# Quantile aggregation over graph neighbours on eight cores: high list slots of several tiles packed into one gather group, and every weighted sum on TensorE

## The chip, the cores and the metric

The kernel runs on the 8 cores of one Trainium2 chip, one graph of the batch on each core, and no core talks to another. The metric is the device time of the slowest core, in microseconds; the time of a kernel is the median of its runs. In the text PE is TensorE, DVE VectorE, ACT ScalarE, POOL GpSimd and SP the engine that issues DMAs.

## The reference

Each graph has 1024 nodes with 64 channels and a sparse symmetric adjacency matrix (a node has about four neighbours, the largest a dozen). Per node: normalise and clip the features, thin out the neighbours of nodes of degree over 10, and take over the neighbours left (and the node itself), channel by channel, a weighted sum of three interpolated quantiles; then two small dense layers and the residual.

```python
h = jnp.maximum(_layernorm(x, axis=-1), 0.0)
...
adj_d = _dilate_adj(adj, mask)          # removes each skip-th neighbour where degree > 10
agg = _weighted_nanquantile_agg(x, adj_d > 0)
#   sort the neighbours' values per channel, then for tau, wt in (0.25,.25), (0.5,.5), (0.75,.25):
#   pos = tau * (m - 1); q = interpolation between sv[floor(pos)] and sv[ceil(pos)]; agg += wt * q
out = (1.0 + EPS_GIN) * x + agg
h = jax.nn.relu(jnp.einsum('bnc,ch->bnh', out, W1) + b1)
y = jnp.einsum('bnh,ho->bno', h, W2) + b2
...
x = x + _L0_gnn_ref(h, adj, nodemask, ...)
```

## The kernel before

**Places and classes.** The kernel ranks the nodes of a graph by degree and gives each a place: eight tiles of 128 places, the nodes with the most neighbours first. `CLASSES` groups the tiles: class 0 is tile 0 with up to 14 neighbour slots, class 1 tile 1 (7 slots), class 2 tiles 2 and 3 (5 slots), class 3 tile 4 (4), class 4 tiles 5 and 6 (3), class 5 tile 7 (2). A pair (tile, slot) is a column: one neighbour for each of 128 places. There are 43 columns.

**Gathering.** The features of the neighbours are fetched by matrix products. For a column a row of 128 keys is spread over all partitions; a comparison with each partition's own key gives a one-hot matrix for each of the 8 node tiles (`gather_hot`, one instruction per group and node tile, on DVE; five of them for group 1 on ACT); and PE multiplies it with the features, which are split in three bf16 parts. So a column costs PE 8 x 3 = 24 products of 64 columns (L1562). Columns come in groups of at most 7 (`GROUPS`, (class, first slot, last slot)), eight groups in all, in four buffers for one-hots and three PSUM banks (5, 6, 7). ACT copies a group's result to `arena` (`take_gathered`), for groups 0 to 5 scaled by `kept`, which clears neighbours that were removed. A group must be copied out before the third after it may begin.

**Keys.** Key rows for groups 0, 1, 6 and 7 are made by PE (`broadcast_row`) and copied by ACT (L1284); those of classes 2, 1 and 5 go through a small tensor in HBM, `turned_rows`, and come back by DMA on SP's queue (`class_rows`, L567), where the second of three waits until group 1 is gathered. Rows of class 0 need the final list (`kept_keys`), so they are made late, inside `gather(2)`. When the first late row is copied, SP issues `place_row` (L571), from which ACT and DVE make the matrices that put the results back in the order of the nodes (`unplace_tiles`, L1387 and L1391: two passes of 1024 columns a tile; DVE makes two tiles).

**Sorting and summing.** DVE sorts each class in place with a network of max and min (L1018, L1026), in the order class 3, 4, 2, 1, 5, 0; a class waits until its groups are copied. The ranks are then summed with weights. For classes 3 and 4 (`SUMMED_BY_POOL`) GpSimd multiplies and adds (L709 to L722), and PE only turns the result (L1585, one product a tile). For the others ACT makes diagonal matrices of weights (`weight_matrices`, L1361), and PE adds one fp32 product per rank and one for the node itself (L1588, L1593). The two layers follow batch by batch (`BATCHES`: classes 3 and 4; 1 and 2; 5; 0), with `hidden_layer` (L1622), `last_layer` (L1639, L1641), splitting in parts (`take_part`, `subtract_part`) and `unplace_batch` (L1673).

**Order.** Each engine's order is written out by hand. PE's is: gather 0, own features, gathers 1 to 4, `sum_class(3)`, gather 5, `sum_class(4)`, gather 6 with the first batch's layers between its node tiles, gather 7, `sum_class(2)`, `sum_class(1)`, `unplace_batch(0)`, the second and third batch, `sum_top` for class 0, and the last batch.

## Time and profile before

| | |
|---|---|
| median of 3 runs | 104.5 us (103.78 to 105.7) |
| profiled execution, whole time | 102.72 us |
| its span, slowest core (core 2) | 101.0 us |
| spans of the 8 cores | 98.1 to 101.0 us |
| PE, DVE, ACT, POOL busy in the span | 83%, 77%, 63%, 21% |

The profile is that of one execution, on its slowest core. Times in it count from the core's first instruction. The busy time of an engine is the union of its instructions; matmuls overlap, so the cost of one is read from the distance of two starts and not from its duration. The adjacency matrix arrives until 18.2 us. From 31 us on PE runs almost without a break, through gathers, sums and layers; the number in brackets behind a row is the time that the engine sat idle before it, with what ended that. Shapes read out<-in, partitions x elements.

### The profile page before, as it was taken

Reading aid. Unit: us, or ns where it says so; the run is one execution under the profiler, and the core shown is the slowest. Engines: PE = TensorE matmul, PEld = TensorE weight load, DVE = VectorE, ACT = ScalarE, POOL = GpSimd, SP = SyncE. Lnnn points to the kernel's source line nnn. Section 1 sums busy time; section 2 is a strip of 40 time slices with the busy share of each in tenths; the row PEclk is TensorE's granted clock in tenths of the full one; section 3 lists DMA queues with packets and bytes.
Section 4 is the critical chain, followed back from the end, with each engine's and each line's share of the span. In section 5 each row is a group of like instructions: output and inputs, shape, how many; then the busy total and the mean of one; then the engine's idle time right before and its main releaser. Section 6 shows DMA issues by size and latency. Waiting matters only on the chain.

```text
span 101.0 us, 4153 instructions; the slowest of 8 cores (98.1 to 101.0 us)
## 1 busy us (share of the span) xinstructions
PE 84.2 (83%) x1740; PEld 70.3 (70%) x1740; DVE 77.3 (77%) x296; ACT 64.0 (63%) x150; POOL 21.4 (21%) x76
## 2 busy tenths in 40 slices
PE   0191897588999999999999999929999999999900
PEld 0170354254568999999999988728999987788900
DVE  1594089899989989999599999999955999930320
ACT  5026788609448999829739999983818693684000
POOL 7995694530000000000631920000000000000000
PEclk9999679999999999999999999996799999999996
DMA  2999999200000520006450000000000000000030
GB/s 41 219 248 292 318 315 361 79 0 3 6 0 14 109 69 6 0 6 71 95 97 0 6 0 6 6 0 0 0 6 0 6 0 0 0 10 0 6 106 17
DMA packets 2931, 6.37 MB, mean 63 GB/s; under 512 B 796, under 2 KB 1372, under 8 KB 2908
## 3 DMA queue, kind: packets, MB, share of 16 engines
q1 hardware_dynamic: 2908, 6.05, 23.0%
q8 instruction: 16, 0.26, 1.0%
q14 instruction: 7, 0.06, 0.2%
HBM read 5.51 MB, written 0.54 MB: 60 GB/s over the span
## 4 chain that ended last, share of the span: by engine, by line
PE 43%; ACT 19%; DMA 18%; DVE 10%; SPq 4%; issue 1%; DVEq 0%; ACTq 0%
DMA adj_in_sb<-in_adj 13%; PE ps L1562 9%; PE ps L1673 5%; DMA place_row<-turned_rows 5%; PE ps L1593 4%; ACT signs L1391 4%; SPq L555 4%; ACT arena L1349 4%; PE ps L1487 4%; PE ps L1641 3%; PE ps L1522 3%; ACT diag L1361 3%; DVE adj_in_sb L862 2%; PE ps L1501 2%; ACT off_place L1387 2%; ACT off_row L1387 2%
## 5 line engine op out<-in xcount | busy, mean ns | idle before, releaser
L1562 PE MATMUL ps<-h_parts,adj_in_sb 128*128 128x64 bf16 x576 | 19.4, 197 | 0.0
L1562 PEld LDWEIGHTS ps<-h_parts,adj_in_sb 128*128 128x128 f16 x576 | 18.8, 101 | 0.6 <-DVE adj_in_sb L862 0.5
L1018 DVE TENSOR_TENSOR arena<-arena 128x256 f32<-128x256 f32 (+5 forms) x45 | 14.2, 337 | 3.0 <-ACT arena L1353 2.2
L1562 PE MATMUL ps<-h_parts,gather_hot 128*128 128x64 bf16 x456 | 14.0, 193 | 0.0
L1562 PEld LDWEIGHTS ps<-h_parts,gather_hot 128*128 128x128 f16 x456 | 13.6, 98 | 0.2 <-issue 0.2
L1256 ACT ACTIVATE signs<-adj_in_sb,below 128x1024 f16<-128x1024 f32 x8 | 9.2, 1148 | 7.1 <-DMA adj_in_sb<-in_adj 7.0
L1026 DVE TENSOR_TENSOR arena<-arena 128x256 f32<-128x256 f32 (+5 forms) x42 | 13.6, 340 | 0.0
L1472 PE MATMUL ps<-eyes,ones_h 128*128 128x256 f16 x53 | 9.2, 328 | 4.6 <-POOL key_rows L621 4.6
L1472 PEld LDWEIGHTS ps<-eyes,ones_h 128*128 128x128 f16 x53 | 5.9, 120 | 7.1 <-POOL key_rows L621 4.6
L709 POOL TENSOR_TENSOR weighed<-arena,wgt 128x64 f32<-128x64 f32 (+1 forms) x8 | 2.6, 361 | 31.3 <-DVE wgt L996 27.5
L1361 ACT ACTIVATE diag<-ident,wgt 128x128 f32<-128x128 f32 x27 | 8.3, 395 | 0.0
L862 DVE TENSOR_SCALAR gather_hot<-class_rows,node_key 128x896 f16<-128x896 f16 (+1 forms) x16 | 6.1, 450 | 1.2 <-DMA class_rows<-turned_rows 1.2
L1375 ACT ACTIVATE y_parts<-ps 128x192 bf16<-128x192 f32 (+1 forms) x9 | 2.6, 294 | 6.1 <-PE ps L1641 3.7
L1349 ACT ACTIVATE arena<-ps,kept 128x64 f32<-128x64 f32 x29 | 6.4, 318 | 0.0
L862 DVE TENSOR_SCALAR adj_in_sb<-key_row,node_key 128x896 f16<-128x896 f16 x16 | 6.1, 456 | 0.0
L1522 PE MATMUL ps<-h_parts,onehot 128*128 128x64 bf16 x192 | 5.9, 193 | 0.0
L1522 PEld LDWEIGHTS ps<-h_parts,onehot 128*128 128x128 f16 x192 | 5.7, 98 | 0.1
L1673 PE MATMUL ps<-y_parts,signs 128*128 128x64 bf16 x168 | 5.7, 193 | 0.0
L1387 ACT ACTIVATE off_place<-place_row,place_key 128x1024 f16<-128x1024 f16 x4 | 4.6, 1150 | 1.8 <-DMA place_row<-turned_rows 1.8
L1673 PEld LDWEIGHTS ps<-y_parts,signs 128*128 128x128 f16 x168 | 5.3, 98 | 0.5 <-issue 0.3
L1462 PE MATMUL ps<-key_rows,ones_h 2*128 2x512 f16 x4 | 1.5, 384 | 4.2 <-ACT signs L1256 4.2
L1593 PE MATMUL ps<-diag,arena 128*64 128x128 f32 x40 | 5.0, 273 | 0.0
(214 smaller groups left out, 161.8 us busy)
## 6 DMA issues: line engine op xcount, KB each, us to landing
adj_in_sb<-in_adj SPq DMA_DIRECT2D x8, 512.0 KB, 10.1
class_rows<-turned_rows SPq DMA_DIRECT2D x1, 416.0 KB, 5.2
x_sb<-in_x SPq DMA_DIRECT2D x1, 256.0 KB, 2.9
table<-h_sb SPq DMA_DIRECT2D x1, 256.0 KB, 7.0
place_row<-turned_rows SPq DMA_DIRECT2D x1, 256.0 KB, 5.1
out<-yb SPq DMA_DIRECT2D x2, 128.0 KB, 2.8
class_rows<-turned_rows SPq DMA_DIRECT2D x1, 224.0 KB, 5.5
class_rows<-turned_rows SPq DMA_DIRECT2D x1, 64.0 KB, 5.3
```

Of the source, the lines that this page charges most:

```text
L862: note(nc.vector.tensor_scalar(like_keys(g, hot_buffers[g % HOT_BUFFERS][:, t, 0:n * P]), keys_of(g), node_key[:, t:t + 1], None, ALU.is_e ...
L1018: firsts.append(larger and note(nc.vector.tensor_tensor(exchange_at(k, m, c, larger), exchange_at(k, m, c, first), exchange_at(k, m, c, se ...
L1026: last = note(nc.vector.tensor_tensor(exchange_at(k, m, c, smaller), exchange_at(k, m, c, first), exchange_at(k, m, c, second), ALU.min), ...
L1256: act.activation(signs[:, t, :], adj_in_sb[:, t, :], ACT.Sign, bias=below[:, 0:1], accum_out=acc[:, t:t + 1]).then_inc(signed, 1)
L1349: last = act.activation(wires(k)[:, s, t, :], gathered_ps[bank_of[g]][:, j, :], ACT.Copy, scale=kept[:, r0 + t, s:s + 1])
L1361: last = act.activation(diag[:, diag_no(k, t, r), :], ident[:, :], ACT.Copy, scale=wgt[:, r0 + t, r:r + 1])
L1387: act.activation(off_row[i][:, :], place_row[:, :], ACT.Abs, bias=place_key[:, r:r + 1], scale=-1.0).then_inc(off_row_ready, 1)
L1472: nc.tensor.matmul(busy_ps[bank], ones_h[:, :], eyes[:, 0:2, :], start=True, stop=True)
L1522: last = nc.tensor.matmul(own_ps[stage][:, r, :], onehot[:, t, r * P:(r + 1) * P], h_parts[:, t, part, :], start=(t, part) == (0, 0), stop ...
L1562: last = nc.tensor.matmul(gathered_ps[bank_of[g]][:, j, :], hot[:, t, j * P:(j + 1) * P], h_parts[:, t, part, :], start=(t, j, part) == (0 ...
L1593: last = nc.tensor.matmul(into, G[:, where[i], t, :], diag[:, diag_no(k, t, i), :], start=False, stop=i == ranks - 1, skip_group_check=True)
L1673: last = nc.tensor.matmul(out_ps[half][:, t, :], unplace[:, r, node * P:(node + 1) * P], y_parts[:, r, part, :], start=(n, t, r, part) == ...
```

## The change

- `GROUPS` has seven groups, each a list of columns. Slots that only the first places of a tile can use (tiles are ordered by degree) no longer have columns of their own: blocks of 32, 64 or 96 places, of seven (tile, slot) pairs, and class 0's slots 10 to 13 for eight places each, are laid together in the 4 columns of group 3, called `PACKED`. Columns fall from 43 to 36.
- The packed group's keys are made late, from the final list; its row is broadcast inside `gather(1)` by 12 narrower products. ACT copies its seven blocks to their places in `arena` and the four small pieces to `small`, which SP moves on by four DMAs. GpSimd clears the slots beforehand (`arena_clear`, about 9 us into the program).
- The sorts of classes 4, 2, 1, 5 and 0 wait for group 3's copies; class 0 for `small_in` too.
- `SUMMED_BY_POOL` is empty: ACT makes 4 matrices for class 3 and 8 for class 4, and PE sums them.
- The rows from `turned_rows` go to groups 2, 4 and 5; their second DMA waits for `own_moved` instead of the second gather. DVE sorts class 3 after the one-hots of group 3 instead of before them.
- The order on ACT is new. More small settings are made on DVE at the start, and flags test more of the list for graphs that don't fit (the general path is not taken here).

```diff
-    GROUPS = [(3, 0, 4), (4, 0, 3), (2, 0, 3), (2, 3, 5), (1, 0, 7), (5, 0, 2), (0, 0, 7), (0, 7, 14)]
-    EARLY = 6
-    SUMMED_BY_POOL = [3, 4]
+    PACKED = 3
+    GROUPS = [[(3, 0, s) for s in range(4)],
+              [(4, 0, s) for s in range(3)] + [(4, 1, s) for s in range(2)],
+              [(2, 0, s) for s in range(5)],
+              [None] * 4,
+              [(2, 1, s) for s in range(4)] + [(5, 0, 0)],
+              [(1, 0, s) for s in range(6)],
+              [(0, 0, s) for s in range(7)]]
...
+    BLOCKS = [(0, 0, 96, 0, 0, 7), (0, 96, 32, 0, 0, 9), (1, 0, 64, 0, 0, 8), (1, 64, 64, 2, 1, 4),
+              (2, 0, 64, 4, 1, 2), (2, 64, 64, 5, 0, 1), (3, 0, 64, 1, 0, 6)]
...
+    SUMMED_BY_POOL = []
...
+                if g == 4:
+                    sp.wait_ge(own_moved, 1)
...
+            quantile_places()
+            rank_distances()
             gather_hot_through(3)
+            sort_together([(3, 0)])
             rank_weights()
             gather_hot_through(4)
             sort_together([(4, 0)])
             gather_hot_through(5)
             read_flags()
-            gather_hot_through(7)
+            gather_hot_through(6)
             sort_together([(2, 0)])
...
+                if g == PACKED:
+                    act.wait_ge(arena_clear, 1 + len([b for b in BLOCKS if b[3] != TOP]))
+                    a = SMALL_AT
+                    act.activation(small[:, :], gathered[a:a + 32, SMALL_COLUMN, :], ACT.Copy).then_inc(small_out, 1)
+                    for j, a, rows_, k, t, slot in sorted(BLOCKS, key=lambda b: b[3] == TOP):
+                        last = act.activation(wires(k)[0:rows_, slot, t, :], gathered[a:a + rows_, j, :], ACT.Copy)
...
+            gather(1, {5: lambda: late_row(0)})
+            gather(2)
+            gather(3, {1: lambda: late_row(1), 4: lambda: late_row(2)})
             gather(4)
             sum_class(3)
             gather(5)
...
-            gather(6, {4: lambda: hidden_layer(0), 7: lambda: last_layer(0)})
-            gather(7, {1: lambda: subtract_part(0, 0), 5: lambda: subtract_part(0, 1)})
+            gather(6, {1: lambda: hidden_layer(0), 4: lambda: last_layer(0), 7: lambda: subtract_part(0, 0)})
+            subtract_part(0, 1)
             sum_class(2)
```

**ScalarE between the late key rows and the first batch's sums.** `arena<-ps,kept` is the copy of a group, `diag` a weight matrix, the pairs `off_place`, `signs` the two passes for one tile of `unplace_tiles`. Before:

```order
L1284 ACTIVATE key_row<-ps 128x384
L1349 ACTIVATE arena<-ps,kept 128x64 x6
L1387 ACTIVATE off_place<-place_row,place_key 128x1024
L1387 ACTIVATE off_row<-place_row,place_key 128x1024
L1391 ACTIVATE signs<-off_place,ones_f 128x1024
L1391 ACTIVATE signs<-off_row,ones_f 128x1024
L1349 ACTIVATE arena<-ps,kept 128x64 x4
L1361 ACTIVATE diag<-ident,wgt 128x128 x10
L1349 ACTIVATE arena<-ps,kept 128x64 x9
```

The same place in the change:

```order
L1318 ACTIVATE key_row<-ps 128x384
L1400 ACTIVATE diag<-ident,wgt 128x128 x4
L1426 ACTIVATE off_place<-place_row,place_key 128x1024
L1430 ACTIVATE signs<-off_place,ones_f 128x1024
L1381 ACTIVATE small<-ps 32x64
L1383 ACTIVATE arena<-ps 64x64 x4
L1383 ACTIVATE arena<-ps 96x64
L1383 ACTIVATE arena<-ps 32x64
L1383 ACTIVATE arena<-ps 64x64
L1400 ACTIVATE diag<-ident,wgt 128x128 x8
L1387 ACTIVATE arena<-ps,kept 128x64 x5
L1400 ACTIVATE diag<-ident,wgt 128x128 x10
```

Four matrices and one tile of `unplace_tiles` now stand ahead of the packed group's eight copies, and eight matrices behind them.

**TensorE from gather 4 to the flag.** L1585 turns GpSimd's sums. Before:

```order
L1562 MATMUL ps<-h_parts,gather_hot 128x64 x168
L1585 MATMUL ps<-ident,rest 64x128
L1562 MATMUL ps<-h_parts,gather_hot 128x64 x48
L1585 MATMUL ps<-ident,rest 64x128 x2
L1745 MATMUL ps<-flag_row 1x1
```

The same place in the change:

```order
L1612 MATMUL ps<-h_parts,gather_hot 128x64 x120
L1638 MATMUL ps<-ident,h_own 64x128
L1643 MATMUL ps<-diag,arena 64x128 x4
L1612 MATMUL ps<-h_parts,gather_hot 128x64 x144
L1638 MATMUL ps<-ident,h_own 64x128
L1643 MATMUL ps<-diag,arena 64x128 x4
L1638 MATMUL ps<-ident,h_own 64x128
L1643 MATMUL ps<-diag,arena 64x128 x4
L1795 MATMUL ps<-flag_row 1x1
```

Three turning products became fifteen; gather 4 has 5 columns instead of 7, and gather 5 has 6 instead of 2.

**ScalarE in the tail**, from the last part of the third batch to the last batch's hidden layer. Before:

```order
L1375 ACTIVATE y_parts<-ps 128x64 x2
L1387 ACTIVATE off_place<-place_row,place_key 128x1024
L1391 ACTIVATE signs<-off_place,ones_f 128x1024
L1368 ACTIVATE layers_sb<-ps 64x128
L1397 ACTIVATE layers_sb<-ps,b1s 128x128
```

The same place in the change:

```order
L1414 ACTIVATE y_parts<-ps 128x64 x2
L1426 ACTIVATE off_place<-place_row,place_key 128x1024
L1426 ACTIVATE off_row<-place_row,place_key 128x1024
L1430 ACTIVATE signs<-off_place,ones_f 128x1024
L1430 ACTIVATE signs<-off_row,ones_f 128x1024
L1407 ACTIVATE layers_sb<-ps 64x128
L1436 ACTIVATE layers_sb<-ps,b1s 128x128
```

Two tiles of `unplace_tiles` instead of one stand ahead of the copy of class 0's sum (`sums_of(3)`).

## Rows read from the trace of the kernel before

**Rows 1.** The page's head: span and instructions of the slowest core
```profile
span 101.0 us, 4153 instructions; the slowest of 8 cores (98.1 to 101.0 us)
```

**Rows 2.** Spans and mean granted TensorE clock by core
```profile
core 2: 101.0 us, clock 0.958
...
core 6: 99.8 us, clock 0.997
```

**Rows 3.** Timeline of TensorE, core 2: start us, busy us, line, shapes, [idle before]
```profile
31.08 2.96 PE L1562 MATMUL ps<-h_parts,gather_hot 128*128 128x64 bf16 x96
...
39.93 4.36 PE L1562 MATMUL ps<-h_parts,gather_hot 128*128 128x64 bf16 x144
44.13 1.21 PE L1562 MATMUL ps<-h_parts,adj_in_sb 128*128 128x64 bf16 x36
...
57.17 0.43 PE L1585 MATMUL ps<-ident,rest 128*64 128x128 f32 x2
...
59.03 0.65 PE L1585 MATMUL ps<-ident,rest 128*64 128x128 f32 x4
...
67.93 0.20 PE L1639 MATMUL ps<-b_parts,ones_h 3*128 3x64 bf16 x1 [1.77 <-ACT layers_sb L1397]
...
76.25 1.25 PE L1593 MATMUL ps<-diag,arena 128*64 128x128 f32 x10
77.34 0.38 PE L1588 MATMUL ps<-ident,h_own 128*64 128x128 f32 x2
```

**Rows 4.** Windows, core 2: busy time (x instructions) of each engine, PEclk after POOL's
```profile
68.00:69.00 1.00, 1.00 (x6) 0.78 (x6) 0.98 (x3) 0.00 (x0) 0.00 (x0) 0.86 0.00 0
69.00:70.00 1.00, 1.00 (x10) 0.89 (x10) 0.97 (x4) 0.07 (x1) 0.00 (x0) 0.50 0.00 0
72.00:73.00 1.00, 1.00 (x37) 1.00 (x35) 0.96 (x4) 0.95 (x4) 0.00 (x0) 0.93 0.00 0
```

**Rows 5.** Timeline of TensorE, core 6
```profile
32.19 2.96 PE L1562 MATMUL ps<-h_parts,gather_hot 128*128 128x64 bf16 x96
...
68.12 0.20 PE L1639 MATMUL ps<-b_parts,ones_h 3*128 3x64 bf16 x1 [1.25 <-ACT layers_sb L1397]
```

**Rows 6.** Timeline of ScalarE, core 2: copies, key rows, matrices, one-hots
```profile
41.49 0.25 ACT L1316 ACTIVATE arena<-ps 128x64 f32<-128x64 f32 x1
41.59 0.26 ACT L1315 ACTIVATE h_own<-ps 128x64 f32<-128x64 f32 x1
...
46.06 1.31 ACT L1349 ACTIVATE arena<-ps,kept 128x64 f32<-128x64 f32 x6
47.25 1.71 ACT L1284 ACTIVATE key_row<-ps 128x512 f16<-128x512 f32 x3
...
53.09 1.15 ACT L1387 ACTIVATE off_place<-place_row,place_key 128x1024 f16<-128x1024 f16 x1 [1.79 <-DMA place_row<-turned_rows]
...
57.26 0.90 ACT L1349 ACTIVATE arena<-ps,kept 128x64 f32<-128x64 f32 x4
58.05 3.03 ACT L1361 ACTIVATE diag<-ident,wgt 128x128 f32<-128x128 f32 x10
```

**Rows 7.** Timeline of VectorE, core 2: one-hots (L862) and the sort of class 4 (53.04)
```profile
40.73 2.72 DVE L862 TENSOR_SCALAR adj_in_sb<-class_rows,node_key 128x768 f16<-128x768 f16 x8
...
45.99 2.19 DVE L862 TENSOR_SCALAR adj_in_sb<-class_rows,node_key 128x512 f16<-128x512 f16 x8
48.09 0.47 DVE L996 TENSOR_REDUCE wgt<-tent 128x96 f32<-128x288 f32 x1
...
53.04 0.41 DVE L1018 TENSOR_TENSOR arena<-arena 128x256 f32<-128x256 f32 x1
...
55.03 2.76 DVE L862 TENSOR_SCALAR gather_hot<-class_rows,node_key 128x256 f16<-128x256 f16 x8
```

**Rows 8.** Timelines of ScalarE and TensorE, core 2, the tail
```profile
89.10 1.14 ACT L1387 ACTIVATE off_place<-place_row,place_key 128x1024 f16<-128x1024 f16 x1
...
92.41 0.48 PE L1622 MATMUL ps<-layers_sb,w1s 64*128 64x128 f32 x2
```

More of the change, by code:

```diff
@@ L106, in quantile_gnn, with slots_at @@
     TOP = 0
-    GROUPS = [(3, 0, 4), (4, 0, 3), (2, 0, 3), (2, 3, 5), (1, 0, 7), (5, 0, 2), (0, 0, 7), (0, 7, 14)]
-    EARLY = 6
-    SUMMED_BY_POOL = [3, 4]
+    PACKED = 3
[8 more added lines that the diff above has]
+              (2, 0, 64, 4, 1, 2), (2, 64, 64, 5, 0, 1), (3, 0, 64, 1, 0, 6)]
+    SMALL_COLUMN, SMALL_AT, SMALL_ROWS, SMALL_SLOTS = 3, 64, 8, [10, 11, 12, 13]
+    UNUSED = (3, 96, 32)
+    def slots_at(k, t):
+        whole = {s for group in GROUPS for c in group if c and c[:2] == (k, t) for s in [c[2]]}
+        steps = [(rows, s + 1) for _, _, rows, k2, t2, s in BLOCKS if (k2, t2) == (k, t)]
+        if k == TOP:
+            steps.append((SMALL_ROWS, SMALL_SLOTS[-1] + 1))
+        return [(P, len(whole))] + sorted(steps, key=lambda step: -step[0])
+    SUMMED_BY_POOL = []
     UNPLACE_BY_SCALAR = [4, 5, 1, 2, 7, 0]
@@ L138, in quantile_gnn @@
     ROW_BANKS, rows_through = [], []
-    for g, (first, n) in enumerate(group_cols):
-        if GROUPS[g][0] not in ROW_TILES:
-            for a in range(first, first + n, ROWS):
-                ROW_BANKS.append(("keys", a, min(ROWS, first + n - a)))
+    for g, n in enumerate(columns):
+        if g not in PLACED_ROWS:
+            for a in range(0, n, ROWS):
+                ROW_BANKS.append((g, a, min(ROWS, n - a)))
         rows_through.append(len(ROW_BANKS))
@@ L351, in quantile_gnn @@
         row_at, at = {}, 0
-        for g, (_, n) in enumerate(group_cols):
-            if GROUPS[g][0] not in ROW_TILES:
+        for g, n in enumerate(columns):
+            if g not in PLACED_ROWS:
                 row_at[g] = at
@@ L1441, in _ @@
             take_part(2, 2)
-            unplace_tiles(5, 1)
+            unplace_tiles(4)
             sums_of(3)
```

173 lines of the change are left out of this document (93 added, 80 removed).

## Prediction

> **What bounds the kernel now.** First the page and the list of cores: core 2 is the slowest with 101.0 us, core 6 is the slowest of those at a high clock with 99.8 [rows 1, 2]. The profiled execution as a whole took 102.72 us, 1.7% under the median of 104.5; the sum is made against it and then carried over to the median by that ratio. Next the timeline of PE. From 31.1 us on it runs without pause but for one wait: at 67.9 us, after 1.77 us of idle time, `last_layer(0)` gets its input from ScalarE [rows 3]. ScalarE was late because its first `unplace_tiles` sat 1.79 us waiting for the transfer of `place_row` [rows 6]. The windows show what the wait also cost: the granted clock falls to 0.50, the lower level of 1.2 GHz, about a microsecond after PE resumed (0.86 over 68 to 69 us), and is 0.93 over 72 to 73 us, so 3.4 us pass at half speed and 1.7 us are lost [rows 4]. Core 6 waited 1.25 us at the same place, and its mean clock is 0.997: no fall there [rows 2, 5]. Core 6 started its gathers 1.1 us after core 2 (32.19 against 31.08) and still ended first [rows 3, 5]. So the bound is PE, in three parts: its work, its waits for ScalarE, and on the slowest core a stretch at the lower clock.
>
> **Work on PE.** 144 products take from 39.93 to 44.13, 29.2 ns each [rows 3]. Seven columns fewer are 7 x 24 = 168 products, 4.90 us. The row broadcasts about cancel (20 full ones become 12 full and 12 narrow). Summing on PE: five fp32 products take from 76.25 to 77.34, 0.218 us each [rows 3]; 15 of them are 3.3 us, in place of the two short pieces of 0.43 and 0.65 us busy [rows 3], some 0.9 from start to start. That adds 2.4 us. Net: 4.9 less, 2.4 more, 2.5 us off.
>
> **ScalarE and the packed group.** This is the step that decides where the rest goes. PE is at 39.9 at the start of gather 1, as now. Gather 1 takes 120 x 0.0292 = 3.5 us and the packed row 0.3, gather 2 3.5, gather 3 2.8 and two row banks 0.4: gather 3 ends at 50.4, and its second row bank is ready at 49.5. ScalarE copies that until 49.9 (a copy of up to 512 columns takes 0.5 from start to start, 1.71 busy for three [rows 6]). Then come the 4 matrices of class 3 at 0.29 (3.03 for ten [rows 6]), until 51.1. One tile of `unplace_tiles` is two passes that can't overlap, 1.04 + 1.15 = 2.2 us (four take 53.09 to 57.26 for a pair of tiles [rows 6]), until 53.3. Its transfer no longer holds it: `place_row` is issued once the packed row is copied, near 43.6 by the same sum, and has 7.5 us.
>
> Only then come the packed group's eight copies. Nothing in the trace takes part of the partitions of a bank and puts them elsewhere. From below: a plain 64-column copy without a scale takes 0.10 (41.49 to 41.59); from above, one scaled by `kept` takes 0.20 (46.06 to 47.25 for six) and a 512-column copy 0.5 [rows 6]. I take 0.10, since form and width are those of the first row: 0.8 us, group 3 released at 54.1; by the ends of the bounds 54.1 to 57.3.
>
> The Trainium skill, "ScalarE: Activation LUTs", section What ACT_TABLE_LOAD costs, says that a per-partition scale operand adds some 93 ns and that a plain 64-column activation takes about 146 ns in a row of them; the difference of the two rows agrees with the first, and by the second the eight copies would take 1.2 us and everything behind them 0.4 more.
>
> Queued behind: VectorE. It is through the one-hots of group 4 near 50.9: it makes group 2's eight from 40.9 (640 columns, 0.30 each, between 0.26 for 512 and 0.33 for 768 [rows 7]), the distances, group 3's until 45.9, sorts class 3 in 2.2 (what that sort takes now without the two steps laid into it), weights at 48.5 (now begun at 48.09 [rows 7]), and eight more. Then `sort_together([(4, 0)])` must wait for group 3, since class 4 has a block in it: 3.2 us of idle time that it does not have now. Sorting class 4 takes 2.0 us (53.04 to 55.03 [rows 7]), to 56.1, and the first one-hot of group 5 another 0.4. PE needs that at 39.9 + 456 gathers at 0.0292 + 0.7 of rows + 1.2 of `sum_class(3)` = 55.1. So **PE waits 1.4 us at gather 5**, 56.5 to begin.
>
> From there PE sets the pace again: gather 5 is 4.2, `sum_class(4)` 2.2, gather 6 4.9 us with the first batch's layers in it, whose input ScalarE has ready in time, since only one tile of `unplace_tiles` precedes it. **A short wait of 0.8 us** follows: `subtract_part(0, 1)` now stands right behind gather 6, while ScalarE makes seven matrices (2.0) and two copies (0.25 each, my value between 0.10 and 0.5 [rows 6]) in the time of three node tiles (1.8 us). `sum_class(2)` then begins at 71.4 instead of 76.0, 4.6 us earlier: 2.5 of work, and waits and slow clock of 4.3 (1.77 and 1.7, the rest small ones) that become 2.2.
>
> **The tail.** ScalarE makes two tiles (4.2 us) between group 6's copy and `sums_of(1)`, and seven matrices before `hidden_of(1)`: PE would be there 0.5 us sooner. So its last stretch begins 4.1 us earlier than now. Behind the third batch ScalarE now makes two tiles of `unplace_tiles` where it makes one at 89.10 [rows 8]. That is 85.0 + 4.2 + 0.3 for `sums_of(3)` = 89.5, while PE would reach `hidden_layer(3)` at 92.41 - 4.1 = 88.3 [rows 8]: **1.1 us of wait**. VectorE does not decide the end: class 0's group is copied at about 72.3, and from the release of group 3 the sorts are work without a gap, which ends 2 us before PE needs the last of it.
>
> **Costed at nothing.** GpSimd's memsets and VectorE's small settings at the start lie under the adjacency transfer until 18 us; if the start were exposed they would be 1 us together. The four transfers of `small` have 18 us until class 0 is sorted. The wider `kept_keys` cast (0.1) lies under gather 1. GpSimd's 6 us of sums vanish from an engine that nobody waits for but PE. Its one visible effect now is on VectorE: eight one-hots of 256 columns took 2.76 us beside it, eight of 512 columns 2.19 without [rows 7]. VectorE waits for group 3 anyway, so nothing of that reaches PE.
>
> **The sum.** Core 2: 4.6 - 0.5 - 1.1 = 3.0 off, 98.0. But 1.7 of it is the clock, and the slowest core will be one that starts late, as core 6, 1.1 later: 99.1. So 101.0 becomes 99.1, 1.9 us off; 102.72 becomes 100.8, and 104.5 x 100.8/102.72 = 102.5 us. With copies at 0.15 it is 102.9, and with the small waits gone 101.7.
>
> **Rivals.**
>
> *The clock falls in the new wait.* PE idles 1.4 us ahead of gather 5 on all cores. A wait of 1.77 led to the fall, one of 1.25 did not [rows 3, 5], so 1.4 lies between and nearer to the second. If a late core falls, half speed for 3.4 us costs 1.7: 104.2, no change to speak of.
>
> *The transfer was worth more than the profile shows.* The timed runs are 1.8 us longer than the profiled one, and the wait for `place_row` and the fall behind it are the parts of the path that depend on memory. The change takes the transfer off the path with 2 us and more to spare. If those 1.8 us stood there, about that much more is won: 100.8. Against it: a longer start, or transfers at the start, would do the same and stay.
>
> *Slower.* The packed group's copies take from other partitions than they write to, and the trace has no such copy. If each took p, everything behind group 3 moves by 8 x (p - 0.10), as VectorE and then PE wait for it. The gain of 1.9 is used up at p = 0.34; at 0.5, the longest copy in the rows, it is 3.2 later, 105.7; over 2% slower (106.6) from p = 0.61. Waits of that length would also let the clock fall, 1.7 more, so that it decides from p = 0.4 on. Against it: the engine's copies of 64 columns all stand at 0.10 to 0.20.
>
> *The gain of work shows whole*, all waits hidden: not counted apart, it would need group 3 to be released by 51.
>
> **How the numbers follow.** 2% is about what a measurement of this kernel can tell from no change. Forecast 0.42 (101.7 to 103.3; 0.18 of it below 102.4, the bound for faster), clock 0.20, transfer 0.22, slow copies 0.10, and 0.06 for things near no change. Faster is 0.18 + 0.22 = 0.40, slower 0.10, the rest 0.50. The range reaches from the transfer's case, 100.6, to just above the clock's, 105.0; the slow copies are left out of it.
>
> **What would show it.** In the changed profile: PE idle before gather 5 by 1 to 2 us, waiting for the one-hots of VectorE, and VectorE idle some 3 us before class 4's sort, waiting for ScalarE's copies; the packed copies 0.10 apart; `place_row` no longer waited for; no wait of ScalarE's at `last_layer(0)`; PE waiting for ScalarE at `hidden_layer(3)` by about 1 us; clock 1.00 from 60 us on. Wrong would be the forecast if gather 5 starts without a wait (then it is faster), or if the clock reads 0.50 behind it, or if VectorE's class 0 ends after PE needs it.

## The result and the profile after

The changed kernel is slower. The median is 108.35 us (106.89 to 109.14, 4 runs) against 104.14 us for the kernel before on the same chip (103.27 to 105.7, 4 runs). The ratio is 1.050, with a 95% interval from 1.027 to 1.072. It is formed from undisturbed runs alone, so it is not the quotient of the two medians. Forecast were 102.5 us, in a range from 100.6 to 105.0.

The profiled execution took 106.89 us in all, and its slowest core, core 5, 104.9 us (core 2 with 101.0 before, [rows 1]). The page's head, the busy time of the engines and the granted clock:

```profile
span 104.9 us, 3887 instructions; the slowest of 8 cores (101.8 to 104.9 us)
...
PE 83.8 (80%) x1600; PEld 69.0 (66%) x1600; DVE 74.2 (71%) x300; ACT 66.1 (63%) x164; POOL 16.1 (15%) x67
...
PEclk9999589958999999999999975999999999999996
```

The share of PE fell from 83% to 80%: there is a little less work and there are more gaps. The list of cores for the kernel after (span and mean granted clock) shows that this is not one bad core. None of the eight is under 101.8 us, where the eight before lay between 98.1 and 101.0:

```profile
core 1: 101.8 us, clock 0.974
...
core 5: 104.9 us, clock 0.941
core 6: 102.9 us, clock 0.976
```

The timeline of PE on core 5 shows where PE sat idle (the number in brackets, with what ended it; "issue" means that it waited for nothing that the profile shows). These are all the gaps of 0.15 us or more from 38 us on:

```profile
46.89 0.20 PE L1612 MATMUL ps<-h_parts,gather_hot 128*128 128x64 bf16 x1 [0.49 <-issue]
...
51.44 0.68 PE L1612 MATMUL ps<-h_parts,adj_in_sb 128*128 128x64 bf16 x18 [0.68 <-issue]
...
61.78 5.91 PE L1612 MATMUL ps<-h_parts,gather_hot 128*128 128x64 bf16 x144 [2.43 <-DVE gather_hot L885]
...
78.41 0.26 PE L1700 MATMUL ps<-y_parts,minus_ident 128*128 128x64 bf16 x3 [0.75 <-ACT y_parts L1414]
...
87.44 0.20 PE L1689 MATMUL ps<-b_parts,ones_h 3*128 3x64 bf16 x1 [0.20 <-ACT layers_sb L1436]
...
96.45 0.48 PE L1672 MATMUL ps<-layers_sb,w1s 64*128 64x128 f32 x2 [1.08 <-ACT layers_sb L1407]
```

The wait for `place_row` and the fall of the clock at 68 us [rows 3, 4] are gone. In their place stand two stops that no engine causes (46.89 and 51.44), and a wait of 2.43 us for the one-hots of group 5. What that last wait did to the clock is in the windows of core 5 (busy time and count of PE, PEld, DVE, ACT, POOL, then the granted clock):

```profile
61.00:62.00 1.00, 0.22 (x6) 0.25 (x7) 1.00 (x5) 1.00 (x6) 0.00 (x0) 0.95 0.01 2
62.00:63.00 1.00, 1.00 (x23) 1.00 (x21) 1.00 (x4) 1.00 (x6) 0.00 (x0) 0.50 0.00 0
...
65.00:66.00 1.00, 1.00 (x34) 1.00 (x32) 1.00 (x4) 0.35 (x2) 0.00 (x0) 0.84 0.00 0
```

PE resumes at 61.78, and from 62 us on the clock is at its lower level of 1.2 GHz (0.50) until it rises between 65 and 66 us (0.84). The 144 products of gather 5 then take 5.8 us in place of the 4.2 of [rows 3]. Six of the eight cores show that; the other two, cores 1 and 2, keep 4.36 us (busy) though they waited 2.42 us as well, so the length of the wait does not decide alone.

Behind the wait for the one-hots is VectorE, which waits 5.55 us for the packed group's copies before it sorts class 4:

```profile
59.22 0.42 DVE L1044 TENSOR_TENSOR arena<-arena 128x256 f32<-128x256 f32 x1 [5.55 <-ACT arena L1383]
...
61.22 2.72 DVE L885 TENSOR_SCALAR gather_hot<-placed_rows,node_key 128x768 f16<-128x768 f16 x8
```

And ahead of those copies stands ScalarE's work:

```profile
53.99 1.27 ACT L1400 ACTIVATE diag<-ident,wgt 128x128 f32<-128x128 f32 x4
55.17 1.14 ACT L1426 ACTIVATE off_place<-place_row,place_key 128x1024 f16<-128x1024 f16 x1
56.34 1.15 ACT L1430 ACTIVATE signs<-off_place,ones_f 128x1024 f16<-128x1024 f16 x1
57.51 0.22 ACT L1381 ACTIVATE small<-ps 32x64 f32<-32x64 f32 x1
57.63 1.46 ACT L1383 ACTIVATE arena<-ps 64x64 f32<-64x64 f32 x7
58.99 2.15 ACT L1400 ACTIVATE diag<-ident,wgt 128x128 f32<-128x128 f32 x7
```

There is no bracket behind 55.17: `place_row` is in time, as forecast. The eight copies (one of `small`, seven to `arena`) reach from 57.51 to 58.99, 1.48 us, where the forecast had 0.8.

### The profile page after: what moved, and what is told of

Read it like the earlier page. It is cut to its first block, busy times and chain, and to the rows that moved or that the text cites. A ratio compares the mean times of both kernels' runs of the same rounds, so it can differ in the third digit from the quotient of the medians.

```text
span 104.9 us, 3887 instructions; the slowest of 8 cores (101.8 to 104.9 us)
## 1 busy us (share of the span) xinstructions
PE 83.8 (80%) x1600; PEld 69.0 (66%) x1600; DVE 74.2 (71%) x300; ACT 66.1 (63%) x164; POOL 16.1 (15%) x67
## 4 chain that ended last, share of the span: by engine, by line
PE 50%; ACT 21%; DMA 12%; issue 4%; SPq 4%; DVE 4%; DVEq 0%; ACTq 0%
PE ps L1612 20%; DMA adj_in_sb<-in_adj 12%; ACT diag L1400 6%; PE ps L1562 5%; ACT signs L1430 4%; PE ps L1527 4%; SPq L567 3%; ACT off_place L1426 3%; PE ps L1691 3%; ACT signs L1291 2%; PE ps L1541 2%; ACT off_row L1426 2%; PE ps L1723 2%; PE ps L1504 2%; PE ps L1643 2%
## 5 line engine op out<-in xcount | busy, mean ns | idle before, releaser
L1612 PE MATMUL ps<-h_parts,gather_hot 128*128 128x64 bf16 x480 | 16.5, 199 | 2.9 <-DVE gather_hot L885 2.4
L1612 PEld LDWEIGHTS ps<-h_parts,gather_hot 128*128 128x128 f16 x480 | 15.9, 103 | 3.2 <-issue 3.2
L1612 PE MATMUL ps<-h_parts,adj_in_sb 128*128 128x64 bf16 x384 | 12.4, 193 | 0.7 <-issue 0.7
L1612 PEld LDWEIGHTS ps<-h_parts,adj_in_sb 128*128 128x128 f16 x384 | 11.8, 98 | 1.4 <-issue 1.3
L1400 ACT ACTIVATE diag<-ident,wgt 128x128 f32<-128x128 f32 x39 | 12.0, 393 | 0.0
L1643 PE MATMUL ps<-diag,arena 128*64 128x128 f32 x64 | 8.1, 273 | 0.0
L1643 PEld LDWEIGHTS ps<-diag,arena 128*64 128x64 f32 x64 | 7.2, 137 | 0.0
L790 DVE MAX8 word_int<-ps 128x8 int32<-128x256 f32 x8 | 3.0, 422 | 4.2 <-PE ps L1504 4.2
L1504 PE MATMUL ps<-signs,eyes 128*128 128x512 f16 x16 | 5.8, 504 | 0.0
L1318 ACT ACTIVATE key_row<-ps 128x512 f16<-128x512 f32 (+2 forms) x6 | 3.1, 526 | 3.9 <-PE ps L1582 3.9
```

Source lines behind the costliest of these rows:

```text
L1400: last = act.activation(diag[:, diag_no(k, t, r), :], ident[:, :], ACT.Copy, scale=wgt[:, r0 + t, r:r + 1])
L1504: last = nc.tensor.matmul(fold_ps[:, i % 2, :, :], eyes[:, q, :], signs[:, 2 * i:2 * i + 2, q * NF:(q + 1) * NF], start=False, stop=q == F ...
L1612: last = nc.tensor.matmul(gathered_ps[bank_of[g]][:, j, :], hot[:, t, j * P:(j + 1) * P], h_parts[:, t, part, :], start=(t, j, part) == (0 ...
L1643: last = nc.tensor.matmul(into, G[:, where[i], t, :], diag[:, diag_no(k, t, i), :], start=False, stop=i == ranks - 1, skip_group_check=True)
```

## The experiments

Where nothing else is said, an experiment starts from the changed kernel; the name behind its number is the one that the expectations use. Ratios are to the kernel before on the same chip, with the 95% interval.

**1 and 2 (`e1_copies_first`, `e2_hots_first`). Is the late packed group the cause?** The first changes ScalarE's order, the second VectorE's.

```diff
-            weight_matrices(3)
-            unplace_tiles(0, 1)
             take_gathered(3)
+            weight_matrices(3)
+            unplace_tiles(0, 1)
```

> Only ScalarE's order differs from the changed kernel: the packed group's eight copies stand ahead of the matrices of class 3 and the tile of unplace (1.2 and 2.3 us in the changed kernel's trace). Theory: what the change lost is the late release of the packed group. VectorE's idle time before the sort of class 4 falls from 5.55 to about 2 us, PE's wait of 2.3 to 2.4 us at gather 5 falls to under 0.3, and the clock stays at its upper level behind it, so that gather 5 takes 4.3 instead of 5.8 us: some 3.5 us in all, 108.35 becomes about 105, no change against the kernel before. Rival: the wait moves on (the matrices of class 3, then the unplace tile, come late) and the time stays within 1 us of the changed kernel's 108.35.

```diff
-            gather_hot_through(4)
-            sort_together([(4, 0)])
             gather_hot_through(5)
+            sort_together([(4, 0)])
```

> Only VectorE's order differs from the changed kernel: the one-hots of group 5 (8 pieces of 768 columns, 2.6 us) are made ahead of the sort of class 4, in the time in which VectorE sat idle. Theory: PE's wait at gather 5 goes altogether and the clock fall behind it too, 3.5 to 4 us, 108.35 becomes about 104.5. ScalarE is as late as before the edit, so if ScalarE's lateness reached PE by another way than VectorE (the rival), a wait of 1 us or more appears at the sum of class 4 or at the layers in gather 6 and the time is above 106.

Measured were 104.36 us for the first, ratio 1.007 (1.003 to 1.012), and 104.13 us for the second, against 103.61 us for the kernel before (the second too close to it to tell apart). Either order alone takes back 4 of the 5%, about as expected; only VectorE's wait ahead of the sort of class 4 stayed longer in the first than the 2 us expected, 3.53 us on core 4. The gaps on PE's timeline, core 4 of the first:

```profile
46.22 0.20 PE L1612 MATMUL ps<-h_parts,gather_hot 128*128 128x64 bf16 x1 [1.29 <-issue]
...
50.77 0.69 PE L1612 MATMUL ps<-h_parts,adj_in_sb 128*128 128x64 bf16 x18 [0.68 <-issue]
...
73.90 0.26 PE L1700 MATMUL ps<-y_parts,minus_ident 128*128 128x64 bf16 x3 [0.75 <-ACT y_parts L1414]
...
91.93 0.49 PE L1672 MATMUL ps<-layers_sb,w1s 64*128 64x128 f32 x2 [1.08 <-ACT layers_sb L1407]
```

The wait at gather 5 is gone and so is the slow stretch behind it; the two stops are still there (1.29 and 0.68 us), and the waits of 0.75, 0.19 and 1.08 us are as they were. The late packed group is the largest loss. But without it the kernel is only level with the one before: 2.5 us less work on PE still does not show.

**3 (`e8_busy_in_wait`). The clock apart from the wait.** 18 products that nothing reads fill the wait.

```diff
             sum_class(3)
+            pe.wait_ge(evacuated[2], 1)
+            keep_busy(18, 7)
             gather(5)
```

> The changed kernel with 18 products more, which nothing reads, on PE ahead of gather 5, in the wait of 2.3 to 2.4 us there (about 0.11 us each, 1.9 us). Theory: the clock falls behind that wait because PE stood idle: with the products it stays at its upper level, gather 5 takes 4.3 us on every core instead of 5.8 on six of eight, the start of gather 5 stays where it is, and the time falls by 1.5, to about 106.9. Rival: the clock falls there for another reason, and gather 5 still takes 5.8 us.

Measured: 107.09 us, ratio 1.027 (1.022 to 1.032). PE on core 3:

```profile
58.88 2.14 PE L1512 MATMUL ps<-eyes,ones_h 128*128 128x256 f16 x18
61.39 4.36 PE L1612 MATMUL ps<-h_parts,gather_hot 128*128 128x64 bf16 x144 [0.37 <-DVE gather_hot L885]
```

Gather 5 has 4.36 to 4.40 us busy on seven cores and 4.62 on the eighth (with the clock at 1.00 there too), where it was 5.91 on six, and PE still waits 0.25 to 0.38 us behind the 18 products, so that its start stays where it was. So PE's idleness made the clock fall, and that cost 1.5 us on the cores where it fell.

**4 (`e7_copies_sorted`). What a packed copy costs.** Copies in the order of the partition they read from first.

```diff
-sorted(BLOCKS, key=lambda b: b[3] == TOP):
+sorted(BLOCKS, key=lambda b: ([64, 0, 96].index(b[1]), b[3] == TOP)):
```

> Only the order of the packed group's copies differs from the changed kernel: those that read from partition 64 up come together, then those from partition 0, then the one from 96. In the trace of e2_hots_first two such copies in a row stand 0.12 to 0.13 us apart where both read from the same first partition, and 0.21 to 0.23 apart where it changes. Theory: the first partition decides, the eight copies take 1.49 - 3 x 0.1 = 1.2 us instead of 1.49, and PE's wait at gather 5 is 0.3 shorter. Rival: 0.2 is the price of a copy of this form in any order, and the eight take 1.5 us again.

One run: 106.98 us. ScalarE on core 5:

```profile
57.63 0.22 ACT L1381 ACTIVATE small<-ps 32x64 f32<-32x64 f32 x1
57.75 1.10 ACT L1383 ACTIVATE arena<-ps 64x64 f32<-64x64 f32 x7
58.76 1.84 ACT L1400 ACTIVATE diag<-ident,wgt 128x128 f32<-128x128 f32 x6
```

The eight take 1.13 us in place of 1.48, and PE's wait at gather 5 is 2.06 to 2.08 us on every core and not 2.31 to 2.43. The first partition decides: from start to start, 0.10 to 0.12 us where the next copy reads from the same first partition, 0.21 to 0.23 where that changes. The clock still fell behind this wait on three of the eight cores. The estimate of 1.2 us for eight plain copies, from the Trainium skill, "ScalarE: Activation LUTs", section What ACT_TABLE_LOAD costs, lies near the sorted order; the order as written costs 0.3 more.

**5 (`e4_sums_only`). The sums alone.** The kernel before with `SUMMED_BY_POOL = []` and nothing else of the change (ScalarE makes the matrices of class 3 ahead of `unplace_tiles(0)` and those of class 4 behind `take_gathered(3)`).

> The kernel before with one half of the change: all weighted sums on PE, none on GpSimd, groups as they were. My sum gives 15 products of 0.22 us for two short pieces of 0.9: 2.4 us more on PE, less what VectorE gains without GpSimd beside it (nothing, as PE is the bound): 104.14 becomes 106.5. Rival: ScalarE, with 11 matrices of 0.29 us more, is later still at the last layer of batch 0, whose wait grows from 1.8 to about 5 us: 109.

Measured: 105.7 us, ratio 1.024 (1.016 to 1.033), 2.5 us. PE on core 7:

```profile
60.46 0.43 PE L1590 MATMUL ps<-ident,h_own 128*64 128x128 f32 x2
60.73 1.04 PE L1595 MATMUL ps<-diag,arena 128*64 128x128 f32 x8
...
70.06 0.20 PE L1641 MATMUL ps<-b_parts,ones_h 3*128 3x64 bf16 x1 [1.13 <-ACT layers_sb L1397]
```

The term of 2.4 us for the sums is confirmed, and the wait at `last_layer(0)` grew on no core beyond the 1.77 of before. This half of the change is pure cost.

**6 (`e3_late_transfers`). The stops: the transfers of place_row and the weights.**

```diff
-            sp.wait_ge(rows_out, LATE + 1)
+            sp.wait_ge(gathered_sum, 2)
             sp.dma_start(place_row[:, :],
```

> Only the transfers differ from the changed kernel: place_row and the four weight transfers are issued once gather 1 is through (about 47.5 to 48 us, as in the kernel before) and not at 43.6 to 46.2. Theory: the 0.5 to 2.4 us that PE lost inside gather 1 and gather 2, for which no semaphore stands, come from these transfers in flight; they go, and PE reaches gather 3 earlier by 0.9 to 2.4 us. Because gather 5 waits for VectorE anyway, most of that is not seen in the time: 0.5 to 1 us at most. Rival: the loss belongs to the place in the program, not to the transfers, and stands there with the same length.

Measured: 106.82 us, ratio 1.028 (1.023 to 1.033). The expectation held for half: the second stop (six products into gather 3) is gone on all eight cores, the first (ahead of the last product of gather 1) is there on all eight with 0.58 to 2.35 us, here on core 6:

```profile
46.99 0.20 PE L1612 MATMUL ps<-h_parts,gather_hot 128*128 128x64 bf16 x1 [2.24 <-issue]
```

**7 (`e5_quiet_stretch`). All rows early, place_row late** (from experiment 2).

```diff
-                if g == 4:
-                    sp.wait_ge(own_moved, 1)
```

> The kernel with the one-hots of group 5 first (e2_hots_first), and its transfers moved away from the stretch from 42 to 47 us: the rows for the groups 4 and 5 are sent right behind those for group 2, from 33 us on, and place_row and the weights once gather 1 is through. Theory: PE's stop of 0.3 to 2.4 us at the same product of gather 1, for which no semaphore stands, comes from the transfers of placed rows still in flight there (they were issued until 38.7 us and took 4 to 7 us to land), as the later stop of 0.4 to 1.2 us went when place_row was sent later. Both stops go, and the time falls from 104.13 by 1.4 to 2, to about 102.5. Rival: the stop belongs to the place in the program, whatever is in flight: it stays near 1.4 us and the time stays within 0.5 us of 104.13.

Measured: 106.9 us, ratio 1.024 (1.017 to 1.031), a miss. Both stops went, but a longer one of 1.7 to 4.4 us stands earlier, three products into gather 1, and the clock falls behind it on five cores. Core 1:

```profile
42.86 2.70 PE L1609 MATMUL ps<-h_parts,gather_hot 128*128 128x64 bf16 x87 [2.22 <-issue]
```

**8 (`e6_last_tile_vector`). The last unplace tile on VectorE** (from experiment 2; `unplace_tile(0)` behind `weigh_top()`, one tile fewer on ScalarE).

> The kernel with the one-hots of group 5 first (e2_hots_first), and the last unplace tile (node tile 0) made by VectorE, in the 6.1 us that it sits idle behind its last weighted slots, and not by ScalarE (2.1 us there, 0.44 us on VectorE). Theory: PE's wait of 1.08 us at hidden_layer(3) goes and the time falls by as much, from 104.13 to 103.1. Rival: VectorE is late with the slots that sum_top needs once that wait is gone, and the time stays.

Measured: 103.62 us against 104.19; the ratio is not told from 1. The wait of 1.08 us is gone on all cores.

**9 (`e9_transfers_as_before`). Transfers timed as in the kernel before** (from experiment 8; the rows for groups 4 and 5 wait for `rows_out >= LATE + 1`, place_row for gather 1).

> The kernel with the one-hots of group 5 first and the last tile on VectorE (e6_last_tile_vector), its transfers timed as in the kernel before: the rows for the groups 4 and 5 once the first late row is copied (43.6 us), place_row and the weights behind gather 1 (47.5 us), nothing in flight from about 40 to 44 us. PE's stops stand one block of some 128 products apart (three products into gather 1, its last product, six products into gather 3), and went where transfers were moved away, so the theory is: PE's instructions come in blocks, and a block is late where transfers are in flight ahead of it. Then the stop at the last product of gather 1 goes or falls under 0.3 us, one at the next block, near 50 us, may take its place; the time falls by 1 to 1.5 against the kernel it is built on. Rival: the stop at the end of gather 1 stays near 1.7 us.

Measured: 104.15 us, ratio 1.011 (1.002 to 1.019): no gain, the time expectation missed. But the place moved as the theory said, on all cores. Core 5:

```profile
53.16 1.06 PE L1612 MATMUL ps<-h_parts,gather_hot 128*128 128x64 bf16 x31 [1.68 <-DVE gather_hot L885]
55.62 4.32 PE L1612 MATMUL ps<-h_parts,gather_hot 128*128 128x64 bf16 x89 [1.39 <-issue]
```

No stop until 52 us. Then VectorE is late, since the rows come late, and a stop stands 31 products into gather 4. Four places have shown stops now: three products into gather 1, ahead of its last one, six into gather 3, and 31 into gather 4. Counted along PE's program, with the broadcasts, they are 128, 127 and 128 products apart. Each product is a weight load and a matmul, so that is 256 instructions. The profile's page of the changed kernel lists a DMA queue for them (packets, MB, share of 16 engines):

```profile
q8 instruction: 14, 0.23, 1.0%
```

That is 14 packets of some 16 KB, and the traces have the time of each. They show what the stops are: for all 133 stops of 0.15 us or more behind 25 us in the nineteen traces (all cores), such a packet landed 1.1 to 1.6 us before PE resumed; in experiment 13, which has no stop, they land 1.4 to 2.8 us before PE is at the same places. On core 5 of the changed kernel one starts at 44.44, takes 0.91 us, and PE resumes at 46.89. The packets themselves are not slow there (0.9 to 1.2 us for nearly all of the 133); they start late. Ahead of the stop of 4.36 us in experiment 7 the packet began 9.6 us after the one before it, where core 2 of experiment 13 has 3.7 to 4.2 us. So PE runs out of instructions, because the next block of them was sent for, or served, too late while data were moving.

By the Trainium skill, "Runtime: NRT & Kernel Launch", section Instruction fetch mechanics, an engine's instructions are fetched by a DMA queue in blocks of 256 instructions, at a cost that is mostly hidden. The packets agree with the block; where PE stops the cost is not hidden, with up to 4.4 us for one.

**10 (`e10_waits_removed`). The other waits removed** (from experiment 8): copies sorted and ahead of the matrices of class 3, node tile 4 on VectorE, the matrices of class 1 ahead of `take_part(0, 0)`.

> The kernel with the one-hots of group 5 first, the last tile on VectorE, the packed group's copies sorted by their first partition and ahead of the matrices of class 3, one more unplace tile (node tile 4) on VectorE in place of ScalarE, and the seven matrices of class 1 made ahead of take_part(0, 0), where ScalarE sat idle 2.1 us. Theory: no wait of PE for another engine is left but the 0.2 us at last_layer(1), the wait of 0.75 at subtract_part(0, 1) goes too, and the time is 0.8 under that of e6_last_tile_vector, some 1.3 under the kernel before. Rival: VectorE, with 0.9 us more of tiles, is late with the slots of sum_top, and the time stays near that of the kernel before.

Measured: 102.94 us, ratio 0.993 (0.988 to 0.998). The 0.75 at `subtract_part(0, 1)` became 0.42, not 0.

**11 (`e11_sums_on_gpsimd`). Sums back on GpSimd** (from experiment 10).

```diff
-    SUMMED_BY_POOL = []
+    SUMMED_BY_POOL = [3, 4]
```

> e10_waits_removed with the sums of the classes 3 and 4 on GpSimd again, as in the kernel before: it takes the other half of the change back. Theory: the 15 products of 0.22 us are pure cost to PE, 2.4 us less, since GpSimd has class 4 done about 3.6 us after its sort, near 61 us, and PE asks at 62. The time is 2 to 2.4 under that of e10_waits_removed, the fastest kernel here. Rival: GpSimd beside VectorE makes the one-hots of group 6 slower (eight of 256 columns took 2.76 us beside it, eight of 512 columns 2.19 without) or is late itself, and a wait of 1 us or more appears at sum_class(4) or in gather 6.

Measured: 100.44 us, ratio 0.970 (0.954 to 0.986), 2.4 us under experiment 10, as expected. On two cores PE waits for GpSimd by 0.47 and 0.84.

**12 (`e13_before_same_order`). The same order without packing**, as the counterpart.

> The kernel before, without packing, with only the reordering that e11_sums_on_gpsimd has: the node tiles 4 and 0 of unplace on VectorE, one fewer ahead of the fourth group's copy on ScalarE, the matrices of class 1 ahead of take_part(0, 0). The difference between this one and e11 is what the packing alone is worth. Theory: 168 products at 0.0292 us are 4.9 us, less the stops of 1.4 to 2 us that only the packed version has, so e11 is 3 us faster; this one loses its wait of 1.1 to 1.8 us at last_layer(0) and the clock fall behind it, and stands 1 to 2 us under the kernel before. Rival: the order alone brings nearly all, this one ends within 1 us of e11 and the packing is worth under 1 us.

Measured: 100.91 us, ratio 0.973 (0.967 to 0.979). From 31.5 us on no core has a wait of 0.15 us or more, no stop either, and the cores are close together:

```profile
core 7: 99.3 us, clock 0.955
```

The rival holds: 2.7% come from the order alone (two tiles moved to VectorE among it), and packing, which takes 4.9 us of products off PE, adds 0.3% at this stage, which the intervals of experiments 11 and 12 can't tell from nothing.

**13 (`e12_rows_left_out`). Row transfers left out** (from experiment 11; the one-hots of groups 4 and 5 are made from rows that are there already, so these two groups gather wrong nodes with the same work).

> e11_sums_on_gpsimd with the three transfers of rows for the groups 4 and 5 left out: their one-hots are made from rows that lie in the chip already, so those two groups gather wrong nodes, with the same instructions and the same amount of work. place_row is sent as before. Theory: the stop at the last product of gather 1 (up to 2.4 us here) comes from those transfers and goes on every core; the one six products into gather 3 comes from place_row and the weights, and stays at 0.4 to 1.8 us; no stop appears elsewhere. The time falls by about 1.4, the mean stop, and by up to 1 more where a clock fall followed it: 98 to 99. Rival: the stop stays, then it belongs to something else that happens at 44 us.

Measured: 100.46 us, the same as experiment 11. Neither stop is on any core, also not the one that I had put down to place_row. The time did not follow, as PE now arrives sooner and finds GpSimd late with class 4 on every core (1.59 to 1.71 us), and the clock falls behind that wait on three cores, here the wait on core 2:

```profile
61.35 0.65 PE L1637 MATMUL ps<-ident,rest 128*64 128x128 f32 x4 [1.70 <-POOL rest L747]
```

**14 to 16 (`e14_one_piece`, `e15_row_apart`, `e16_rows_sooner`). Which of the transfers?** In order: `4: [(24, 5)]` for `4: [(24, 4), (56, 1)]` in `PLACED_ROWS` of experiment 11 (group 4's fifth column then gathers wrong nodes, with the same work); in the unpacked kernel of experiment 12, the seventh row of class 1 sent alone; in the same, the second transfer waiting for `own_moved` in place of the second gather.

> e11_sums_on_gpsimd with the rows of group 4 sent in one transfer of five rows in place of one of four and one of a single row (its fifth column then gathers wrong nodes, with the same work). The single row is the smallest of the four transfers and lands last, 7.4 us after its issue, and it alone has packets of 256 B. Theory: it is what holds PE up at the last product of gather 1: that stop, 0.5 to 2.4 us on seven of eight cores in e11, falls under 0.3 on all. Rival: the number of bytes or the time of the transfers counts, and the stop stays near 1.5 us.

> e13_before_same_order, where PE has no stop on any core, with the last of the seven rows of class 1 sent in a transfer of its own, at about 45 us. Theory of the small packets: a stop of 0.5 to 2 us appears on PE between 46 and 56 us. Rival: none appears, as the time at which rows are in flight counts and not the size of their packets.

> e13_before_same_order with the rows of the classes 1 and 5 (224 and 64 KB) sent once the first own tiles are moved, near 38 us, as the packed kernels do, and not behind gather 1. Theory of the time: transfers in flight from 38 to 45 us hold up the block of instructions that PE needs in gather 1 or at its end, and a stop of 0.5 to 2 us appears between 40 and 48 us. Rival: none appears, and it is the form of the transfers that counts.

One run each: 101.33, 101.22 and 105.05 us, beside 101.85 for the kernel before. Experiment 14 clears the first stop on all eight cores, where experiment 11 has it on seven; the second is left on cores 0 and 5 (2.32 and 0.40 us). PE on core 7 runs through gather 1 and 2:

```profile
44.12 1.03 PE L1610 MATMUL ps<-h_parts,gather_hot 128*128 128x64 bf16 x30
44.99 4.36 PE L1610 MATMUL ps<-h_parts,adj_in_sb 128*128 128x64 bf16 x144
```

In the unpacked kernel, neither the lone row (0.53, 0.29 and 0.22 us on three cores) nor the early time (two cores; on core 2 0.31 and then 1.86) makes a stop on every core:

```profile
46.15 0.57 PE L1563 MATMUL ps<-h_parts,gather_hot 128*128 128x64 bf16 x14 [0.31 <-issue]
...
56.08 0.54 PE L1563 MATMUL ps<-h_parts,adj_in_sb 128*128 128x64 bf16 x13 [1.86 <-issue]
```

So the lone row, sent while others are in flight at 38 to 45 us, goes with the stop at the end of gather 1; each of the two by itself does it seldom. One rival is left: to send it with its neighbours also makes three transfers in flight two, and no run here tells the form of the row from that number. The profile's list of transfers (size, median us from issue to landing) on core 2 of the changed kernel shows the smallest taking longest, as it does on seven of the eight cores:

```profile
placed_rows<-turned_rows SPq DMA_DIRECT2D x1, 160.0 KB, 4.5
placed_rows<-turned_rows SPq DMA_DIRECT2D x1, 128.0 KB, 5.4
...
placed_rows<-turned_rows SPq DMA_DIRECT2D x1, 32.0 KB, 7.4
```

Of the transfers of rows it alone has packets of 256 B. The Trainium skill, "DMA: Bandwidth & Descriptors", section Specifications, sets 512 B as the least size for full rate; the packets on core 5 agree with it, at 15 ns for 256 B and 44 ns for 1024 B, 17 against 23 bytes a ns. But 128 packets of 15 ns on 16 engines are 0.1 us, so that rate does not explain 7.4 us.

**17 (`e17_row_first`). The lone row first** (from experiment 11), and `sum_class(4)` behind the third node tile of gather 6. No run tells the two edits apart in the time.

```diff
+            sp.dma_start(placed_rows[4][:, 4:5, :]...,
+                         turned_rows[56:57, :]...).then_inc(rows_in[4], 16)
             for g, pieces in PLACED_ROWS.items():
...
-            sum_class(4)
...
-            gather(6, {1: lambda: hidden_layer(0), 4: lambda: last_layer(0), 7: ...})
+            gather(6, {2: lambda: sum_class(4), 4: lambda: hidden_layer(0), 6: lambda: last_layer(0), 7: ...})
```

> e11_sums_on_gpsimd with two edits. The single row of group 4 is sent first of all rows, near 33 us, where its packets have 10 us until PE needs the block of instructions at the end of gather 1; and sum_class(4) stands behind the third node tile of gather 6, not ahead of it, since GpSimd was 1.7 us late there wherever the stops were gone. Theory: the single row held PE up in gather 1 by its time and form together (alone it gave 0.2 to 0.5 us at 45 us in the unpacked kernel), so the stop of 0.5 to 2.4 us goes, no wait for GpSimd takes its place, and the time falls by 1.3 to 1.7 from e11's 0.970 of the kernel before to about 0.955. Rival: the stop moves to an earlier block, as it did when all rows were sent early, and the time stays at 0.970.

Measured: 99.23 us against 103.42, ratio 0.948 (0.937 to 0.960), the fastest kernel of all. The stop at the end of gather 1 is gone on all cores (core 2 has 0.29 us one place earlier); the second is left on cores 0 and 2 (1.22 and 2.32 us), and core 2, with the longest stop, is the slowest; its clock stays at 1.00 behind the stop and falls only at 83 us, for some 3 us, with no stop or wait of over 0.2 us ahead of that:

```profile
core 2: 97.9 us, clock 0.960
core 3: 94.5 us, clock 0.973
```

```profile
40.83 2.70 PE L1612 MATMUL ps<-h_parts,gather_hot 128*128 128x64 bf16 x87 [0.29 <-issue]
...
50.78 0.69 PE L1612 MATMUL ps<-h_parts,adj_in_sb 128*128 128x64 bf16 x18 [2.32 <-issue]
```

Sent at 33.8 us, the lone row lands after 2.8 us (core 1; 2.7 to 4.6 over the eight cores, where the changed kernel has 5.0 to 7.4):

```profile
placed_rows<-turned_rows SPq DMA_DIRECT2D x1, 32.0 KB, 2.8
```

Against experiment 12, packing (with the moved `sum_class(4)`) now brings 2.5% more, some 2.5 us of the 4.9: VectorE's top slots are 0.5 us late on six cores, and core 2 loses its stop of 2.32 us and a stretch at the lower clock.

## Why the prediction was wrong

Two steps failed. "I take 0.10" for each packed copy was too little (0.185 measured), and so was the wait of 1.4 us built on it (2.43), behind which the clock fell. And transfers were priced only by who waits for their data, which left PE's stops out of the sum (1.2 us).

The forecast for the slowest core was 99.1 us, measured were 104.9. The parts, on core 5: two stops 0.5 + 0.7 = 1.2; a wait at gather 5 longer by 1.0; the clock behind it 1.5; a start 1.4 us later than the late core of the forecast; and 0.6 that the gathers and rows before gather 5 took longer than my sum (from 33.57 to 59.35 they are 25.8, less the stops 24.6, where 55.1 - 31.1 = 24.0 was summed). Together 5.7 of 5.8.

- **What bounds it** was right: PE's work, its waits, and the clock on the slowest core. Experiment 12 shows it best: with only the order changed and two tiles moved to VectorE, PE's waits are gone and the kernel before falls by 2.7%.
- **Work on PE** was right for the sums: 2.4 forecast, 2.5 measured (experiment 5). The 4.9 us of products are gone as well, but no run isolates them in the time, as the stops came with them.
- **ScalarE and the packed group** was right in mechanism and place, wrong in size. Forecast were 3.2 us of idle time of VectorE and 1.4 of PE; they are 5.55 and 2.43. The mis-sized term is "I take 0.10, since form and width are those of the first row": eight copies cost 1.48 and not 0.8, because their first partition changes five times. That is 0.7 of the 1.0; the rest is small differences along the chain, none over 0.25 us. The row chosen was of copies that all start at partition 0: it holds where the first partition stays (0.10 to 0.12 in experiment 4), and says nothing of a change. VectorE's idle time also holds PE's stops, since the last key rows come out of PE inside gather 3 and reach ScalarE later by as much: it is 7.46 on core 2 behind a stop of 2.41, and 3.67 in experiment 4 on the cores 0 and 2, which have none. PE's own wait does not grow with the stops (2.42 on core 2), as PE comes later too.
- **The clock.** The step "1.4 lies between and nearer to the second" was sound for 1.4, but with 2.4 us the case that I gave 0.20 came true on six cores of eight. That rival's condition hung on the same uncertain term as the forecast, and it should have had a larger chance: any slower copy made the wait longer and the fall likelier at once. Length alone does not decide it: cores 1 and 2 waited 2.42 us without a fall. "Slower" was worked out as slow copies alone, with the gain used up at 0.34 and the case deciding from 0.4 with the clock; at 0.185 a copy (1.48 for eight) the kernel was slower all the same, since the stops came on top.
- **Missing altogether:** the stops. The prediction does not ask what the transfers meet on the DMA engines: the change has rows still landing while gather 1 runs, where the kernel before sends none between the first and the end of gather 1 and has two stops of 0.18 and 0.24 us on eight cores. What they meet are PE's blocks of instructions (experiment 9).
- **Small waits:** `subtract_part(0, 1)` 0.75 for 0.8, `hidden_layer(3)` 1.08 for 1.1, `last_layer(1)` 0.19 for 0.5, none at `last_layer(0)`: right.
- **The slowest core:** that it would be one that starts late was right. Core 5 starts gather 0 at 33.57, since its clock fell at 20 to 25 us. Whether the change has a part in that is open: a start of gather 0 above 33.4 us is in the profiles of five of fourteen packed kernels, and in none of the five without packing.
- **The transfer rival** (100.8 us) has nothing for it: its wait did go, and the time rose.

Still open is why a block of instructions starts late beside the lone row and rarely beside larger transfers of the same time; the runs show the pairing, not the way.

## What to carry to other kernels

A step that gathers scattered pieces late (here the packed group) should be asked first who waits for all of it at once, and be put ahead of everything on its engine that has slack; either reordering, of a few lines, was worth some 4 us here. Count what is in flight on the DMA engines wherever a long unrolled stretch of matmuls runs, since its instructions come the same way, and try the smallest transfer first or merged with its neighbours. Price each half of a change alone, and the order too: here one half was 2.4 us of cost; with it taken back and the waits gone the kernel came to 0.948 of the one before, of which the order alone gives 0.973.

## What was not expected of the hardware

- PE can stop for 0.2 to 4.4 us with no semaphore in play, in the packed kernels at places 127 or 128 products apart, and where it stops depends on what the DMA engines carry (experiments 6, 7, 9, 13, 14, 17). PE resumes 1.1 to 1.6 us after a packet of 16 KB on the queue of its instructions has landed.
- ScalarE's 64-column copies from PSUM start 0.10 to 0.12 us apart from the same first partition, and 0.21 to 0.23 apart when it changes (experiment 4).
- A one-row transfer of 32 KB took 5.0 to 7.4 us to land where one of 160 KB took 2.9 to 4.5 (changed kernel, eight cores), and 2.7 to 4.6 when sent first (experiment 17).
